# One graph network: one variance and one reciprocal for the three norms of a node step, and h2 added on VectorE in the message part

## The edit

Node rows: `bn_aggr` goes. `bn_stats` leaves, for a slot, the mean of its even elements, their sum of squared deviations, and the same two of its odd elements. Four VectorE instructions now make the mean and the variance of all three norms of a step at once from them (`variances`): the sums of the means and of the squares (24 columns), the difference of the means, that difference squared and scaled, and the total (12 columns each). One root on ScalarE (`roots`), one reciprocal and one product on VectorE (`invert`) serve 12 columns. The buffers are now indexed by the step, and `BEHIND` says how many steps a norm's group is behind it. `variances()` stands ahead of `late()`; the one root stands where root 2 and root 1 stood, and root 0's place in ScalarE's queue is empty.

Messages: TensorE leaves h2 out of `upd`; VectorE adds it while it takes `upd` from PSUM into a new buffer y in SBUF (`new_y`), and then measures y there; ScalarE norms y from SBUF. What waited for the normed rows or for `upd` to be free (TensorE's next `upd`, ScalarE's reuse of h2) now waits for y. In z, the four products by Wm1b now come first and the four by Wm1c after them, with the wait for eT between.

```diff
+    BEHIND = (0, 2, 3)
+    def norms(self, n):
+        which = [i for i in range(3) if 0 <= n - self.BEHIND[i] < NODE_GROUPS]
+        return slice(which[0], which[-1] + 1) if which else None
...
         def statistics(i, m, rows_):
-            k = m % self.MV
             after(v, self.scaled[i], m, self.MV)
             for j in range(S):
-                last = nc.vector.bn_stats(stats[:, i, k, j, :], rows_[:, j, :])
-            last.then_inc(self.gathered[i], 1)
-            v.wait_ge(self.gathered[i], m + 1)
-            for j in range(S):
-                last = nc.vector.bn_aggr(mv[:, i, k, j, :], stats[:, i, k, j, :])
-            last.then_inc(self.taken[i], 1)
+                last = nc.vector.bn_stats(stats[:, i, j, :], rows_[:, j, :])
+            if i == (1 if now.start <= 1 < now.stop else now.start):
+                last.then_inc(self.gathered, 1)
+
+        def variances():
+            if now is None:
+                return
+            even, odd = stats[:, now, :, 1:3], stats[:, now, :, 4:6]
+            v.wait_ge(self.gathered, n + 1)
+            nc.vector.tensor_tensor(both[:, now, :, :], even, odd, ALU.add).then_inc(self.joined, 1)
+            nc.vector.tensor_tensor(apart[:, now, :, 0], stats[:, now, :, 1], stats[:, now, :, 4], ALU.subtract).then_inc(self.spread, 1)
+            v.wait_ge(self.spread, n + 1)
+            nc.vector.scalar_tensor_tensor(out=apart[:, now, :, 0], in0=apart[:, now, :, 0], scalar=D / 4.0, in1=apart[:, now, :, 0],
+                                           op0=ALU.mult, op1=ALU.mult).then_inc(self.squared, 1)
+            v.wait_ge(self.squared, n + 1)
+            v.wait_ge(self.joined, n + 1)
+            nc.vector.tensor_tensor(apart[:, now, :, 0], apart[:, now, :, 0], both[:, now, :, 1], ALU.add).then_inc(self.taken, 1)
...
+            v.wait_ge(self.rooted, n + 1)
+            nc.vector.reciprocal(std[:, now, :, 0], std[:, now, :, 0]).then_inc(self.summed, 1)
...
+        variances()
         late()
-        invert(0, n)
-        invert(2, n - 3)
-        invert(1, n - 2)
+        invert()
...
-        root(0, n)
...
-        root(2, n - 3)
-        root(1, n - 2)
+        roots()
...
+                def new_y(m):
+                    W = wide(m)
+                    v.wait_ge(upd_done, m + 1)
+                    freed(v, scaled[1], m, 2)
+                    nc.vector.tensor_tensor(y[:, m % 2, 0:W, :].rearrange(FLAT), ps["upd"][:, 0:W * P], h2[:, m % KEEP, 0:W, :].rearrange(FLAT), ALU.add).then_inc(y_made, 1)
+                    v.wait_ge(y_made, m + 1)
...
                         pe.wait_ge(hT_made, m + 1)
+                        for j in range(S):
+                            nc.tensor.matmul(ps["z"][:, j * P:(j + 1) * P], hT[:, m % 5, j, :], w["Wm1b"][:, :], start=False, stop=False)
                         pe.wait_ge(eT_made, m + 1)
                         for j in range(S):
-                            out = ps["z"][:, j * P:(j + 1) * P]
-                            nc.tensor.matmul(out, hT[:, m % 5, j, :], w["Wm1b"][:, :], start=False, stop=False)
-                            last = nc.tensor.matmul(out, eT[:, m % 2, j, :], w["Wm1c"][:, :], start=False, stop=j == S - 1)
+                            last = nc.tensor.matmul(ps["z"][:, j * P:(j + 1) * P], eT[:, m % 2, j, :], w["Wm1c"][:, :], start=False, stop=j == S - 1)
...
-                        freed(pe, scaled[1], m, 1)
+                        freed(pe, y_made, m, 1)
                         bias_rows(m, ps["upd"], "bu2")
-                        nc.tensor.matmul(ps["upd"][:, 0:W * P], net.ident[:, :], h2[:, m % KEEP, 0:W, :].rearrange(FLAT), start=False, stop=False)
```

More of the change, by code:

```diff
@@ L1304, in __init__ @@
         self.o_out = [sem(f"o_out{k}") for k in range(self.X3R)]
-        self.gathered, self.taken, self.rooted, self.summed, self.inverted, self.scaled = ([sem(f"{n_}{k}") for k in range(3)] for n_ in (
-            "gathered", "taken", "rooted", "summed", "inverted", "scaled"))
+        self.gathered, self.joined, self.spread, self.squared, self.taken, self.rooted, self.summed, self.inverted = (sem(n_) for n_ in (
+            "gathered", "joined", "spread", "squared", "taken", "rooted", "summed", "inverted"))
+        self.scaled = [sem(f"scaled{k}") for k in range(3)]
         self.h2_made, self.h2_turned, self.h2T_made, self.u_done, self.uT_made, self.upd_done, self.y_made, self.yn_made = (sem(n_) for n_ in (
@@ L1359, in vector_step, with invert @@
+        def invert():
+            if now is None:
+                return
+            v.wait_ge(self.rooted, n + 1)
+            nc.vector.reciprocal(std[:, now, :, 0], std[:, now, :, 0]).then_inc(self.summed, 1)
+            v.wait_ge(self.summed, n + 1)
+            nc.vector.scalar_tensor_tensor(out=nmr[:, now, :, 0], in0=both[:, now, :, 0], scalar=-0.5, in1=std[:, now, :, 0],
+                                           op0=ALU.mult, op1=ALU.mult).then_inc(self.inverted, 1)
         m = n
@@ L1415, in scalar_step, with roots @@
         inside = lambda m: 0 <= m < NODE_GROUPS
-        def root(i, m):
-            if inside(m):
-                k = m % self.MV
-                act.wait_ge(self.taken[i], m + 1)
-                nc.scalar.activation(self.std[:, i, k, :, 0], self.mv[:, i, k, :, 1], ACT.Sqrt, bias=self.net.eps[:, 0:1]).then_inc(self.rooted[i], 1)
+        def roots():
+            now, k = self.norms(n), n % self.MV
+            if now is not None:
+                act.wait_ge(self.taken, n + 1)
+                nc.scalar.activation(self.std[:, k, now, :, 0], self.apart[:, k, now, :, 0], ACT.Sqrt, bias=self.net.eps[:, 0:1], scale=1.0 / D
+                                     ).then_inc(self.rooted, 1)
         def normed(i, m, out, rows_, func, made):
-            act.wait_ge(self.inverted[i], m + 1)
+            at = m + self.BEHIND[i]
+            act.wait_ge(self.inverted, at + 1)
             for j in range(S):
-                last = nc.scalar.activation(out[:, j, :], rows_[:, j, :], func, bias=self.nmr[:, i, m % self.MV, j, :], scale=self.std[:, i, m % self.MV, j, :])
+                last = nc.scalar.activation(out[:, j, :], rows_[:, j, :], func, bias=self.nmr[:, at % self.MV, i, j, :], scale=self.std[:, at % self.MV, i, j, :])
             last.then_inc(made, 1)
```

16 lines of the change are left out of this document (9 added, 7 removed).

## What the kernel has to compute

```python
h = jnp.maximum(_layernorm(x), 0.0)
x = x + gat(h, edges, edge_attr_16)          # L0: two attention layers
h = jnp.maximum(_layernorm(x), 0.0)
x = x + light_gcn(h, edge_weight, src, dst)  # L1: three weighted sums over edges
h = jnp.maximum(_layernorm(x), 0.0)          # "h2" in the kernel
m = relu(concat(h[src], h[dst], edge_attr_64) @ Wm1 + bm1) @ Wm2 + bm2
agg = segment_sum(m, dst)
y = h + relu(concat(h, agg) @ Wu1 + bu1) @ Wu2 + bu2
x = x + layernorm(y) * gamma + beta          # L2: "x3" in the kernel
h = jnp.maximum(_layernorm(x), 0.0)          # "h3"
x = x + gcnii(h, edges)                      # L3: x0, then three convolutions
```

## Baseline

| | |
|---|---|
| median of 3 runs | 6148.73 us (6146.95 to 6151.94) |
| the profiled execution | 6145.34 us, span of the trace 6143.5 us |
| busy: PE, DVE, ACT, POOL | 3467.2, 4192.4, 2931.2, 3718.8 us |
| node rows (with the sums of L1) | from 2385 to about 3600 us of the span |
| messages | from 4348 to about 5034 us of the span |

### One profiled run, no edit

How to read it: one execution, slowest core, us unless ns; L and a number is a source line. 1 busy time by engine, 2 the same in 40 slices (tenths; PEclk the granted TensorE clock), 3 DMA queues, 4 the chain that set the end, 5 groups by cost and what they waited for, 6 DMA issues and landing times. The chain is left out here.

```text
span 6143.5 us, 75033 instructions
## 1 busy us (share of the span) xinstructions
PE 3467.2 (56%) x17286; PEld 2418.9 (39%) x17463; DVE 4192.4 (68%) x16010; ACT 2931.2 (48%) x7129; POOL 3718.8 (61%) x3700
## 2 busy tenths in 40 slices
PE   0535776727310002777777758888699964454443
PEld 0423554727310001444444436666466643343232
DVE  7359998649473995999999967776366655454332
ACT  0954777413000223667666647777466643232110
POOL 0655776757674776536435446664676617676777
PEclk9768999857655555899899879999899986656666
DMA  2224665637222673335435435554344437564333
GB/s 67 79 89 131 200 199 182 202 87 195 59 50 60 175 193 99 112 102 112 109 92 115 105 125 192 189 186 148 92 140 131 134 121 246 182 200 146 123 118 102
DMA packets 512369, 827.34 MB, mean 135 GB/s; under 512 B 108999, under 2 KB 193843, under 8 KB 510796
## 3 DMA queue, kind: packets, MB, share of 16 engines
q1 hardware_dynamic: 396011, 629.55, 31.5%
q0 software_dynamic: 115936, 193.21, 14.0%
HBM read 382.25 MB, written 452.03 MB: 136 GB/s over the span
## 5 line engine op out<-in xcount | busy, mean ns | idle before, releaser
L3048 POOL DMA_INDIRECT gcn_ring<-GT,gcn_index x588 | 586.3, 997 | 199.0 <-issue 169.2
L3149 DVE SCALAR_TENSOR_TENSOR gcn_acc<-gcn_acc,cont,gcn_ring 128x128 f32<-128x128 f32 x588 | 203.8, 347 | 565.0 <-DMA gcn_ring<-GT,gcn_index 564.1
L1583 POOL DMA_INDIRECT light_ring<-C,light_s_u x392 | 385.0, 982 | 323.4 <-DVE light_acc L1626 215.2
L482 POOL DMA_INDIRECT J<-packed,sort_place x392 | 424.8, 1084 | 155.2 <-issue 121.4
L3231 PE MATMUL gcn_psA<-ident,gcn_h 128*128 128x128 f32 x588 | 154.4, 414 | 600.8 <-DVE gcn_h L3152 600.5
L3198 ACT ACTIVATE gcn_hT<-gcn_psA 128x512 f32<-128x512 f32 x147 | 87.9, 598 | 699.7 <-PE gcn_psA L3231 699.4
L3231 PEld LDWEIGHTS gcn_psA<-ident,gcn_h 128*128 128x128 f32 x588 | 99.5, 207 | 639.2 <-DVE gcn_h L3152 639.2
L1426 ACT ACTIVATE tail_h<-tail_x,tail_nmr,tail_std 128x128 f32<-128x128 f32 x784 | 320.7, 483 | 8.8 <-DVE tail_nmr L1357 8.8
L2302 POOL DMA_INDIRECT out<-source_x,source_own_u x196 | 193.7, 988 | 209.9 <-DVE source_x L2388 164.2
L1477 PE MATMUL tail_psT<-ident,tail_h 128*128 128x128 f32 x784 | 143.6, 313 | 268.2 <-ACT tail_h L1426 268.2
L473 POOL DMA_INDIRECT got_s<-TAB,src_u x196 | 203.7, 1039 | 125.4 <-issue 63.7
(11 more groups left out here) (635 smaller groups left out, 13112.0 us busy)
## 6 DMA issues: line engine op xcount, KB each, us to landing
T<-front_t SPq DMA_DIRECT2D x196, 272.0 KB
C<-light_acc SPq DMA_DIRECT2D x147, 256.0 KB
source_c<-C SPq DMA_DIRECT2D x147, 256.0 KB
GT<-source_r SPq DMA_DIRECT2D x147, 256.0 KB, 2.3
gcn_own<-GT SPq DMA_DIRECT2D x147, 256.0 KB, 3.6
RC<-gcn_own SPq DMA_DIRECT2D x147, 256.0 KB
RG<-gat_rows SPq DMA_DIRECT2D x98, 264.0 KB
front_x<-in_x SPq DMA_DIRECT2D x98, 256.0 KB
```

The costliest lines, as they stand in the source:

```text
L482: nc.gpsimd.indirect_dma_start(out=table, out_offset=bass.IndirectOffsetOnAxis(ap=index[:, c:c + 1], axis=0), in_=rows[:, c, :], in_offset ...
L1583: nc.gpsimd.indirect_dma_start(out=ring[:, n % RING, j, :], out_offset=None, in_=tables[h], in_offset=bass.IndirectOffsetOnAxis(ap=index[: ...
L3048: nc.gpsimd.indirect_dma_start(out=ring[:, n % RING, j, :], out_offset=None, in_=net.GT[i], in_offset=bass.IndirectOffsetOnAxis(ap=index[: ...
L3149: nc.vector.scalar_tensor_tensor(out=acc[:, n % 2, j, :], in0=before, scalar=net.cont[:, c:c + 1], in1=ring[:, n % RING, j, :], op0=ALU.mu ...
```

## Expected

VectorE was taken to bind node-row E steps, a three-engine loop N steps, and TensorE's path to z with ScalarE's work behind it the messages; 6145.3 − 53 − 49 = 6043, 6046 in runs, range 5992 to 6100.

## Timing with the edit

Run time went down by 1.7%.

The changed kernel takes 6043.45 us (median of 4 runs, 6036.05 to 6055.11), the kernel before 6150.33 beside it (4 runs, 6146.95 to 6159.24): ratio 0.9834, 95% interval [0.9822, 0.9846]: 102 us less by the ratio, 107 by the medians. The profiled execution took 6036.05 us, its span 6034.3. The forecast was 6046.

A forecast was written before the change was run, and what follows sets the result against it.

The forecast's parts named there:

- E steps: Node-row steps with an early sum, up to their mark (start of yn times gamma): VectorE-bound, from 12.94 to 11.87 us.
- N steps: Node-row steps without an early sum: bound by a loop through VectorE, ScalarE and TensorE, from 10.98 to 10.9 us.
- Rival 1: Node rows: VectorE binds every step, so N steps keep 1.07 us as well; total 5995 us, chance 0.10.
- 1.07 us of VectorE saved per step: Node rows: statistics and inversions save 0.41, 0.41 and 0.57, y's statistics lose 0.30; sum 1.09, taken as 1.07.
- N keeps 0.08: Node rows: of VectorE's saving an N step keeps only 0.08 us, its root starting 4.81 after the mark, not 4.92.
- Node rows 53 us: Node rows: 48 E steps at 1.07 and 51 N steps at 0.08 give 55, less 2 for steps without sums.
- Messages 49 us: Messages: six fewer row changes in z save 1.16 us a step, 45 steps give 52, less 3 for the drain.
- Rival 2: Messages: grouping z's products brings nothing, Wm1c's 64-row products being slow or weight loads not running ahead; 6098 us, chance 0.12.
- h2's product brings nothing, y has cover: Messages: TensorE's freed product only becomes idling for uT; y's 0.87 us delay fits r's wait, with 0.43 left.
- Rivals 3: Node rows: E steps fall into the loop, stopped halfway by TensorE's chain at half clock; 6073 us, chance 0.15.
- Rival 4: Messages: TensorE with less work gets the half clock, making the kernel slower, 6231 us at mean clock 0.75; chance 0.04.
- Rival 5: Both blocks: the gains end in waits and no change is to be seen; chance 0.03.

The follow-up runs named there:

- run 5: The changed kernel with one more unused 128x512 addition on VectorE in each node step: 6089.21 us, ratio 0.9894 to the kernel before.
- run 6: The changed kernel with two more unused 12-column roots on ScalarE between the one root and h3T: 6071.95 us, ratio 0.9865 to the kernel before.
- Run 9: The changed kernel with ten unused TensorE products ahead of h3's turn in node steps with sums: 6033.1 us, ratio 0.9794 to the kernel before.
- Run 2: The kernel before with only the order of z's products changed, four by Wm1b then four by Wm1c: 6101.78 us, ratio 0.9909.
- run 3: The kernel before with only h2 added on VectorE instead of TensorE, z's products still taking turns: 6152.75 us, ratio 0.9998.
- run 1: The kernel before with only the node rows' part of the change, messages as before: 6094.95 us, ratio 0.9907.
- run 4: The changed kernel with z's products in runs of two, so four changes of rows per step: 6065.01 us, ratio 0.9854 to the kernel before.
- run 8: The changed kernel with the messages' turn of h3 moved behind u of the next step: 6028.0 us, ratio 0.9793 to the kernel before.
- run 10: The changed kernel with node sums spread evenly over steps and the messages' turn of h3 later: 6003.06 us, ratio 0.9744 to the kernel before.
- run 11: The changed kernel with sums spread, h3's turn later and ten unused TensorE products per node step: 5972.69 us, ratio 0.9699 to the kernel before.

## Afterwards

### Why the prediction was right

- **What bounds.** Right, and shown from both sides: work on VectorE lengthens E steps by its full price (run 5), instructions behind the root lengthen N steps (run 6). Rival 1, VectorE binding every step, is out.
- **1.07 us of VectorE saved per step.** 0.96 by the rows after. The two pieces that lose `bn_aggr` came as worked out. The mis-sized terms are the small ones: four instructions and their wait cost 0.07 more than counted (0.65 from the first to the sums behind, for 0.60), the single inversion 0.06 more. In the step behind it the four took 0.61 (2516.77 to 2517.38), which makes 1.00. E steps went from a median of 12.88 to 11.89, and not by 1.07.
- **The wait for yn above 60 us, in N alone.** 68.3; E marks hold 0.2 of it.
- **N keeps 0.08.** At the full clock exactly: the shortest N steps (those at the ends left out) went from 10.95 to 10.87. The root of the step shown starts 4.79 after the E mark (2517.49; forecast 4.81). But the N steps' sum fell by 9.7 us, 0.21 a step: the step "N goes from 10.98 to 10.9" took one N step for all. Of 49 steps with one sum or none, 32 took over 11.05 before and 21 after, and the granted clock of the stretch rose from 0.90 to 0.94. Run 9 shows that such long steps come from the clock. The change itself raised it: from 2430 to 3470 us it is 0.90 in the traces of the kernel before and of runs 2 and 3, which keep the old node rows, and 0.93 or 0.94 in those of the changed kernel and of runs 1, 4 and 8. That it rose because E steps became shorter fits run 5, where longer ones brought it down to 0.92, but no run shows that by itself.
- **Node rows 53 us.** 56.5: E gave 45.5 where 51 were counted (48 × 1.07; 46 of them lie between the marks), N and the steps without sums gave 11 where 4 were (51 × 0.08) less 2. The 2 us for steps without sums did not come: the four between the marks took 43.5 after 44.9. So the sum is right by misses of opposite sign, which is luck; the path in each kind of step is not.
- **Messages 49 us.** 49.0 from the first r to the last, and by the mechanism named: 44 steps of 11.88 for 13.04, 51.0. The first four steps of the block took 2.0 longer, which no term has (one r there waits for yn). The 3 us for the drain lie behind the last r, outside this row; there the block's last instruction ends 47.9 after it for 46.7. That the two figures agree is partly luck. Run 2 shows the order of z alone, run 4 prices a change at 0.195. Rival 2 is out: eight products of one row set ran in 1.05 us with 0.86 of weight loads beside them. The rule of the Trainium skill that weight loads overlap products only where the row group differs (TensorE: Matmul & The Clock Gate, Part 3, on what overlaps) doesn't hold here. Another rule of the Trainium skill fits: changing the tiling mode drains the array (TensorEngine Tiling (Array Packing), Key Properties), if products of 64 rows count as another mode. No run shows a drain as such, only the 0.19.
- **"Eight products by Wm1b 0.9 and eight by Wm1c 0.9".** They stand 0.99 and 1.08 apart: the two changes that stay lie in these spans, which the sentence left out and the sum had counted.
- **h2's product brings nothing, y has cover.** Right: run 3 moved nothing, and the weights' wait for uT took up the time. The cover left was forecast at 0.43 and is 0.70 (median; 0.67 and 0.49 at the two r shown), since y takes 0.6 of it (run 3) and not 0.87.
- **Rivals 3, 4 and 5.** E did not fall into the loop, the clock of the messages stayed at 1.00, and both gains are to be seen.

### What to carry to other kernels

Find for each kind of step which loop ends last, and cost an edit in that kind alone: the same 1 us on VectorE was worth 0.99 in one kind of step and 0.08 to 0.2 in the other. A row that spans all repetitions of one instruction, first and last start, gives a block's gain better than a step looked at closely, whose length may hold a spell of the half clock. When an engine's surplus has been moved away, ask what its length had covered: spreading the sums took 19 us off the node rows, and keeping TensorE busy then took off 34 more, where it had taken off 10 without the spreading.

### What the runs showed of the hardware

- A change between products of 128 and of 64 rows costs 0.193 to 0.195 us on TensorE, whichever way it goes (run 4).
- In the node rows TensorE's clock fell to 1.2 GHz (a granted clock of 0.5) in spells that began about the end of an idle piece of 2.2 to 2.5 us; other steps had such a piece too and kept 2.4 GHz (35 spells for some 90 pieces in the changed kernel, 2430 to 3470 us). Ten products without use in it (1.79 us) took the granted clock from 0.94 to 0.99, and the kernel became faster by adding work: from mark to mark by 10.0 us alone, and by 33.5 where the steps had no cover left (1088.2 in run 10, 1054.7 in run 11).
- On VectorE a chained instruction of 12 columns starts 0.21 after the one ahead (2504.95, 2505.16 in the profile after), the price of 4 columns; the successor of the one of 24, which waits for nothing, starts 0.10 behind it. The reciprocal of 12 columns is 0.22 long, that of 4 is 0.17.
